# Routing 18 of 25 graph blocks during the last blocks, the rest beside the first expert tiles

**Profiler page.** One profiled execution on the slowest core, in us unless ns is written; L12 is line 12 of the kernel. 1 busy time (PEld: TensorE's weight loads), 2 busy tenths in 40 slices (PEclk: granted clock), 3 DMA queues, 4 the chain that ended last, 5 costly groups with the idle time before them and its releaser, 6 DMA issues.

```text
span 1421.5 us, 28692 instructions
## 1 busy us (share of the span) xinstructions
PE 1201.3 (85%) x6677; PEld 1015.0 (71%) x6678; DVE 848.0 (60%) x3007; ACT 645.1 (45%) x1969; POOL 795.2 (56%) x1060
## 2 busy tenths in 40 slices
PE   2004998998998999999998254999999999999798
PEld 1003887887887788788887144999999999998343
DVE  5999999999999899000000695344444344443796
ACT  5853555656656556566563000332323232323453
POOL 4874565665665566666751001676766777765122
PEclk7556999999999999999999577999999999999555
DMA  9976677676676656611110823122221222222883
GB/s 314 300 227 246 232 268 268 265 276 262 258 281 260 230 186 236 196 45 42 58 34 30 278 85 133 62 69 74 69 71 63 75 69 71 69 72 58 297 284 102
DMA packets 87468, 231.48 MB, mean 163 GB/s; under 512 B 22145, under 2 KB 34819, under 8 KB 87285
## 3 DMA queue, kind: packets, MB, share of 16 engines
q1 hardware_dynamic: 50401, 167.53, 32.5%
q0 software_dynamic: 26048, 43.47, 10.5%
q10 hardware_dynamic: 10964, 19.96, 4.0%
HBM read 116.42 MB, written 114.25 MB: 162 GB/s over the span
## 4 chain that ended last, share of the span: by engine, by line
PE 54%; DVE 33%; DMA 4%; issue 4%; POOL 2%; ACT 1%; DVEq 1%; SPq 0%; POOLq 0%; ACTq 0%
PE ps L1061 14%; PE ps L1069 14%; DVE mem L1142 12%; DVE mem L1146 12%; PE ps L983 5%; PE ps L969 5%; PE ps L971 5%; PE ps L1089 3%; PE ps L1091 3%; PE ps L1048 2%; DVE mem L1162 2%; DVE mem L1283 1%; DMA mem<-piece_carry,mem 1%; DMA mem<-in_edge_attr_dram 1%; DVE mem L1167 1%
## 5 line engine op out<-in xcount | busy, mean ns | idle before, releaser
L879 ACT ACTIVATE mem<-ps,mem 128x128 f32<-128x128 f32 x452 | 128.8, 368 | 374.8 <-PE ps L1061 374.8
L969 PE MATMUL ps<-mem 128*128 128x250 f32 x800 | 214.1, 391 | 27.2 <-ACT mem L769 25.7
L1061 PEld LDWEIGHTS ps<-mem 128*128 128x128 f32 x1808 | 221.8, 194 | 5.7
L1061 PE MATMUL ps<-mem 128*128 128x128 f32 x1808 | 222.2, 277 | 0.0
L1069 PE MATMUL ps<-mem 128*128 x904 | 213.8, 379 | 0.4 <-issue 0.4
L1142 DVE TENSOR_TENSOR_SCAN mem<-ps,mem 128x80 f32<-128x80 f32 x960 | 207.9, 303 | 0.3
L971 PE MATMUL ps<-mem 128*128 128x250 f32 x800 | 208.1, 383 | 0.0
L1146 DVE TENSOR_TENSOR_SCAN mem<-ps,mem 128x80 f32<-128x80 f32 x960 | 207.8, 308 | 0.0
L621 POOL DMA_INDIRECT expert_rows<-mem x113 | 138.2, 1223 | 113.3 <-DVE mem L1317 66.0
L969 PEld LDWEIGHTS ps<-mem 128*128 128x128 f32 x800 | 156.2, 198 | 47.5 <-ACT mem L769 27.4
L983 PE MATMUL ps<-mem 128*125 128x256 f32 x800 | 180.9, 379 | 0.7 <-ACT mem L769 0.7
(11 more groups left out here) (206 smaller groups left out, 1785.6 us busy)
## 6 DMA issues: line engine op xcount, KB each, us to landing
run_sum<-mem SPq DMA_DIRECT2D x40, 960.0 KB
run_max<-mem SPq DMA_DIRECT2D x40, 960.0 KB, 7.6
mem<-in_edge_attr_dram SPq DMA_DIRECT2D x36, 960.0 KB, 10.3
mem<-in_L_ffn_w_dram SPq DMA_DIRECT2D x32, 512.0 KB, 9.7
mem<-expert_rows SPq DMA_DIRECT2D x22, 512.0 KB, 6.0
x_rows<-mem ACTq DMA_DIRECT2D x25, 256.0 KB, 2.0
x_normed<-mem ACTq DMA_DIRECT2D x25, 256.0 KB, 2.8
mem<-in_x_dram ACTq DMA_DIRECT2D x24, 256.0 KB, 7.8
```

Of the source, the lines that this page charges most:

```text
L879: ins = act.activation(hT[b][:, c, :], bank(2 + b, c * P, (c + 1) * P), ACT.Relu, bias=eb1c[:, bass.ds(e, 1), c])
L969: pe.matmul(h, W1x[:, c, hc * P:(hc + 1) * P], XT[b][:, c, :], start=(c == 0), stop=False)
L1061: ins = pe.matmul(bank(2 + b, f * P, (f + 1) * P), w1now[b][:, c, f * P:(f + 1) * P], XgT[b][:, c, :], start=(c == 0), stop=(c == DC - 1))
```

**Timings so far.**

| what | value |
|---|---|
| median of three runs | 1420.55 us (1414.31 to 1423.67) |
| profiled execution | 1423.21 us, span 1421.5 us |
| TensorE busy (PE) | 1201.3 us, 85% |
| VectorE busy (DVE) | 848.0 us, 60% |
| ScalarE busy (ACT) | 645.1 us, 45% |
| GpSimd busy (POOL) | 795.2 us, 56% |
| DMA | 231.48 MB, 163 GB/s over the span |
| mean granted TensorE clock | 0.884 of full speed |

**Computes.**

```python
# graph layer: 6250 nodes of 256, 100000 edges of 96, sorted by dst
out1 = segment_sum(edge_attr, dst); out2 = segment_max(edge_attr, dst); out3 = out1 / max(cnt, 1)
xn = layernorm(x)
h = relu(concat([xn, out1, out2, out3, u[0]]) @ W1 + b1) @ W2 + b2
x1 = x + (h + xn)
# mixture of 16 experts, two for each node
x2 = layernorm(x1)
topk_vals, topk_idx = top_k(x2 @ gate_w + gate_b, 2)
topk_w = softmax(topk_vals)
expert_out = relu(x2 @ w1[e] + eb1[e]) @ w2[e] + eb2[e]      # w1: 256x512, w2: 512x256
y = x2 + sum(topk_w * expert_out[topk_idx])
out = x1 + layernorm(y) * gamma + beta
```

**Modification.** Blocks are computed in the same order, but x1 and x2 rows are stored in another place (`home`), so that the first 18 blocks computed come first in DRAM. After those 18 blocks VectorE ranks their tokens. For each expert, as many full tiles as its tokens fill become tiles 0 to 53 (and some beyond, by the counts); what is left over goes together with the tokens of the last 7 blocks into the tiles behind. One-hot matmuls of the 18 blocks stand between the layers of steps 20 to 23; those of the last 7 blocks stand behind the expert tiles 19 to 25, with counts behind tile 11. First expert weights are loaded for each tile into a ring of four instead of being held for all experts and copied by VectorE. Second weights are all loaded ahead. x1 rows for the last stage are all loaded beside tiles 8 to 21. KINDS is 86, SURE 54, OPEN 59, EARLY_GROUPS 18, LATE_GROUPS 7, OB 4.

```diff
@@ constants and places
-    OB = 5
+    OB = 4
+    HOT = 3
+    LATE_M = 7
+    EARLY_M = MACROS - LATE_M
+    LC, EC = 2 * LATE_M, 2 * EARLY_M
+    FULLS = EARLY_M * 2 * M // P
+    SURE = (EARLY_M * 2 * M - NX * (P - 1)) // P
+    KINDS = FULLS + NX
+    OPEN = SLOT_TILES - SURE
+    EARLY_GROUPS, LATE_GROUPS = 2 * EC // OB, 2 * LC // OB
+    w1now = [a.take(DC, FF) for _ in range(4)]
+    FX1 = [a.take(2 * (m1 - m0), D) for m0, m1 in BATCHES]
@@ sync
-            with sp.Fori(EARLY, NX) as e:
-                expert_weights(e)
-            sp.wait_ge(dve_free, 1)
-            sp.dma_start(eb2bc, ...)
+            for e in range(NX):
+                sp.dma_start(w2all[:, e], ew2[e].rearrange("(c p) d -> p c d", p=P)).then_inc(w_loaded, 16)
+            def first_weights(i, h, q):
+                if not isinstance(i, int) or i >= 4:
+                    hold(sp, h1_psum, i - 3)
+                e = sp.value_load(texp[0:1, bass.ds(i, 1)], min_val=0, max_val=NX - 1)
+                sp.dma_start(w1now[q], ew1[bass.ds(e, 1)].rearrange("e (c p) f -> p (e c) f", p=P)).then_inc(w1_got[q], 16)
+            sp.wait_ge(texp_ready, 1)
+            sp.wait_ge(hot_used, HOT + EARLY_GROUPS)
+            for i in range(4):
+                first_weights(i, 0, i)
+            sp.wait_ge(h_psum, MACROS * HC)
+            sp.dma_start(eb2bc, ...).then_inc(eb2_loaded, 16)
+            for i in range(4, 28):
+                first_weights(i, i // 4, i % 4)
+                if i == 8:
+                    sp.wait_ge(logits_out, MACROS + 1)
+                    sp.wait_ge(x1_st, (MACROS + 1) * 16)
+                    sp.wait_ge(x2_st, (MACROS + 1) * 16)
+                if 8 <= i < 8 + len(BATCHES):
+                    load_x1(i - 8)
+            in_fours(sp, 52, first_weights, first=28)
+            sp.wait_ge(texp_ready, 2)
+            in_fours(sp, SLOT_TILES, first_weights, first=52)
@@ gpsimd
-            add_rows(MACROS - 1)
-            norm2(MACROS - 1)
-            pool.wait_ge(x2_st, (MACROS + 1) * 16)
-            pool.wait_ge(slots_ready, 1)
-            pool.wait_ge(dve_free, 1)
+            pool.wait_ge(x2_st, (EARLY_M + 1) * 16)
+            pool.wait_ge(slots_ready, 1)
             next_from(0, 0, 0)
+            for i in range(2):
+                slot_rows(i, i // 2, i % 2, EARLY_M * 2 * P)
+                next_from(*after(i, i // 2, i % 2))
+            add_rows(MACROS - 1)
+            for i in range(2, 4):
+                slot_rows(i, i // 2, i % 2, EARLY_M * 2 * P)
+                next_from(*after(i, i // 2, i % 2))
+            norm2(MACROS - 1)
...
@@ tensor
+            def early_slots(lo, hi):
+                for n in range(lo, hi):
+                    pe.wait_ge(oh_ready, n + 1)
+                    for m in range(OB):
+                        ins = pe.matmul(bank(7, SLOTS_AT, SLOTS_AT + KINDS), OL[n % HOT][:, m, :], OH[n % HOT][:, m, :],
+                                        start=(n == 0 and m == 0), stop=(n == EARLY_GROUPS - 1 and m == OB - 1))
+                    ins.then_inc(hot_used, 1)
-            in_pairs(pe, MACROS, gnn_step, ahead=1, first=2)
+            in_pairs(pe, EARLY_M + 2, gnn_step, first=2)
+            gnn_step(20, 10, 0, amid1=lambda: early_counts(0), amid2=lambda: early_counts(1))
+            gnn_step(21, 10, 1, amid2=lambda: early_slots(0, 2))
+            gnn_step(22, 11, 0, lambda: early_slots(2, 5), lambda: early_slots(5, 8), lambda: early_slots(8, 11))
+            gnn_step(23, 11, 1, lambda: early_slots(11, 14), lambda: early_slots(14, 17), lambda: early_slots(17, 18))
+            gnn_step(24, 12, 0)
             router(MACROS - 2)
-            turn_x2(MACROS - 1)
-            router(MACROS - 1)
...
             pe.wait_ge(slots_ready, 1)
             pe.wait_ge(texp_ready, 1)
-            pe.wait_ge(w_loaded, 2 * NX * 16)
+            pe.wait_ge(w_loaded, NX * 16)
+            pe.wait_ge(logits_out, MACROS)
...
-                pe.wait_ge(w1_staged, i + 1)
+                pe.wait_ge(w1_got[q], (h + 1) * 16)
...
+            for i in range(28):
+                expert_step(i, i // 4, i % 4)
+                if i == 1:
+                    turn_x2(MACROS - 1, 4)
+                elif i == 2:
+                    router(MACROS - 1, 5)
+                elif i == 11:
+                    late_counts()
+                elif i == 18:
+                    moved_slots()
+                elif 19 <= i < 19 + LATE_GROUPS:
+                    late_slots(i - 19)
+            in_fours(pe, 52, expert_step, first=28)
+            pe.wait_ge(texp_ready, 2)
+            in_fours(pe, SLOT_TILES, expert_step, ahead=2, first=52)
@@ vector (routing of the early tokens ahead of the tiles, that of the late ones in pieces behind tiles)
+            def hot_rows(n, per, c0, kinds, low, high, lo, hi):
+                for m in range(OB):
+                    kk, j = divmod(n * OB + m, per)
+                    st.mark(dve.tensor_scalar(low[n % HOT][:, m, :], numbers[0:NT], lo[:, kk, j:j + 1], None, ALU.is_equal))
+                    st.mark(dve.scalar_tensor_tensor(out=high[n % HOT][:, m, :], in0=numbers[0:NT, 0:kinds], scalar=hi[:, kk, j:j + 1],
+                                                     in1=code[:, kk, c0 + j:c0 + j + 1].to_broadcast([NT, kinds]), op0=ALU.is_equal, op1=ALU.mult))
+                st.wait()
+                dve.sem_inc(oh_ready, 1)
-            dve.wait_ge(logits_out, MACROS + 1)
+            dve.wait_ge(logits_out, EARLY_M + 1)
...
+            for n in range(EARLY_GROUPS):
+                dve.wait_ge(hot_used, n + 1)
+                hot_rows(n, EC, LC, KINDS, OL, OH, loq, hiq)
...
-                    stage_w1(*after(i, g, b, 2))
                     take_slots(*after(i, g, b, 2))
...
+            for i in range(30):
+                expert_step(i, i // 2, i % 2)
+                if i == 5:
+                    late_first()
...
+                elif 17 <= i < 17 + LATE_GROUPS:
+                    late_hot(i - 17)
+                elif i == 26:
+                    choice_weights()
+                elif i == 27:
+                    late_tables()
```

More of the change, by code:

```diff
@@ L80, in in_pairs, with in_fours, after4 @@
         body(i, i // 2, i % 2)
+def in_fours(eng, n, body, ahead=0, first=0):
+    fours = (n - ahead) // 4
+    with eng.Fori(first // 4, fours) as h:
+        for q in range(4):
+            body(h * 4 + q, h, q)
+    for i in range(4 * fours, n):
+        body(i, i // 4, i % 4)
+def after4(i, h, q, n=1):
+    return i + n, h + (q + n) // 4, (q + n) % 4
 def after(i, g, b, n=1):
@@ L276, in gnn_moe_kernel @@
[L276 to L282, removed]
+        a = Area(mem, WORK_END, TOTAL)
+        OL = [a.take(OB, P, parts=NT) for _ in range(HOT)]
+        OH = [a.take(OB, KINDS, parts=NT) for _ in range(HOT)]
+        a = Area(mem, WORK_END, TOTAL)
+        w1now = [a.take(DC, FF) for _ in range(4)]
@@ new lines, in gnn_moe_kernel @@
+        a = Area(mem, KEPT, W2_AT)
+        XG = [a.take(D) for _ in range(2)]
+        v0 = a.take(2, TILES, parts=NT)
+        ioe, cA, cL, totp, nf, Ii, Ie, n128, e128, jump, rho, n2, I2, I2F, B2, X2 = (a.take(NX, parts=NT) for _ in range(16))
+        extra = a.take(1, parts=NT)
+        V1 = a.take(KINDS)
+        VT = a.take(P, parts=KINDS)
+        Sel = a.take(OPEN, parts=KINDS)
+        M16, R16 = (a.take(NX, parts=KINDS) for _ in range(2))
+        tbase, tau = (a.take(1, parts=KINDS) for _ in range(2))
@@ new lines, in gnn_moe_kernel @@
+        at = a.at
+        Oa, Ob, Rk = (a.take(EC, NX, parts=NT) for _ in range(3))
+        both, cum, keepm, rank = (a.take(NX, EC, parts=NT) for _ in range(4))
+        hiq, loq = (a.take(2, EC, parts=NT) for _ in range(2))
+        tcmp = a.take(SURE, NX, parts=1)
+        tsum = a.take(SURE, parts=1)
+        a = Area(mem, at, W2_AT)
+        OaL, ObL, RkL = (a.take(LC, NX, parts=NT) for _ in range(3))
+        bothL, cumL, keepL, rankL = (a.take(NX, LC, parts=NT) for _ in range(4))
+        hiqL, loqL = (a.take(2, LC, parts=NT) for _ in range(2))
@@ L283, in gnn_moe_kernel @@
+        tcmpL = a.take(OPEN, NX, parts=1)
+        tsumL, tsumF = (a.take(OPEN, parts=1) for _ in range(2))
+        OLL = [a.take(OB, P, parts=NT) for _ in range(HOT)]
+        OHL = [a.take(OB, OPEN, parts=NT) for _ in range(HOT)]
+        a = Area(mem, W_AT, WORK)
+        eb2bc = a.take(NX, D)
+        a.take(2, P)
         XgT = [a.take(DC, P) for _ in range(2)]
-        w1now = [a.take(DC, FF) for _ in range(2)]
         hT = [a.take(FC, P) for _ in range(2)]
         YO = [a.take(D) for _ in range(2)]
-        eb2bc = a.take(NX, D)
@@ L288, in gnn_moe_kernel @@
-        FX1 = [a.take(CB, D) for _ in range(DEEP)]
-        a = Area(mem, ROUTE_END, TOTAL)
+        a = Area(mem, WORK, WORK_END)
+        FX1 = [a.take(2 * (m1 - m0), D) for m0, m1 in BATCHES]
+        a = Area(mem, W2_AT, A1)
         FY = [[a.take(CB, D) for _ in range(2)] for _ in range(DEEP)]
@@ L856, in _ @@
             gnn_step(1, 0, 1)
```

(196 more changed lines are left out.)

276 lines of the change are left out of this document (128 added, 148 removed).

**Forecast.** A chain of dependent steps between blocks and tiles, not an engine's throughput, was taken as the bound. Gain 107 - 20 - 8 - 5 - 4 = 70 us, with 5 us charged for traffic: 1355 us, range 1333 to 1384.

**Effect.** Change in run time: -5.1%.

The changed kernel takes 1348.09 us (median of four runs, 1344.68 to 1352.38) against 1421.92 us for the kernel before beside it: a ratio of 0.9487, 95% interval 0.9465 to 0.9510. The profiled execution's span is 1346.0 us, 75.5 us less than before.

What follows compares the result with a forecast made beforehand.

Steps and rivals of the forecast that it cites:

- The gap: Between last graph block and first expert tile: 106.8 us of nearly idle TensorE goes, some 4 us remain for biases and last logits.
- Early one-hot matmuls: 72 matmuls moved into block steps where TensorE is already full: 0.27 us each, adding 20 us.
- Late one-hot matmuls: 28 matmuls for the last blocks, routed beside the expert tiles: at most 8 us added.
- Counting matmuls: Counts for both the early and late parts of the routing: about 5 us added, an estimate.
- The traffic: First weights loaded per tile, 206 GB/s, about 340 for 14 tiles with residual loads, just over the 315 reached: 5 us charged.
- The way to the slower side: In the tiles, gathers land as late as 8.11 us: 4.75 us a tile, about 1470 us; slower by over 1%: 0.04.
- The last stage: After the expert tiles, paced by TensorE at a clock of 0.50: stays as it is.

**Why the prediction was right, and where a term was off.**

The prediction said 1355 us, 1333 to 1384; the time is 1348.09 us. The main cause was the one it named: the time between the last graph block and the expert tiles, 106.8 us, was a chain of dependent steps (rank on VectorE, one-hot rows, matmuls, gathers), and the change runs that chain while TensorE still computes blocks. The run that shows it kept everything else of the change and started the routing of the early tokens only after the last block's logits: 1422.94 us, a ratio of 1.0005 to the kernel before (0.9993 to 1.0017). Loading weights per tile, dropping VectorE's copies and routing the late tokens beside the tiles together are therefore worth nothing by themselves here: that run had a gap 16.1 us shorter and tiles 17.7 us longer than the kernel before. By the code they make the overlap possible (first weights of all experts do not fit beside the blocks), but the overlap without them was not tried.

Point by point:

- The gap. It was to shrink from 106.8 us to about 4; it shrank to 1.5, from the end of the last second layer to the first transposes. The prediction took 884.21 us, the end of the 106.8, for the first tile's transposes; they are the second tile's. The first tile's start at 881.04 us, with a wait of 2.51 us between, so the time that could be won is the same.
- Early one-hot matmuls, put at 20 us on the path. Doubling them cost 16.7 us, 0.23 us each, so they are on the path one for one. The step was mis-sized by some 3 us. The 0.27 us each was read from a group of ten passes that stands alone behind a wait, start and end included. Inside a group, passes at full clock start 0.112 us apart, in the old ones of 113 columns as in the new ones of 86, and a one-hot matmul is two passes.

The kernel before, in its one-hot stretch: one such group on TensorE's timeline (L1283 makes the one-hot rows), then the stretch by engine (columns in the order window, length, PE, PEld, DVE, ACT, POOL, clock, DMA share, GB/s):

```profile
842.84 1.37 PE L1034 MATMUL ps<-mem 125*128 125x113 f32 x10 [0.60 <-DVE mem L1283]
...
829.00:868.00 39.00, 29.66 (x190) 26.55 (x190) 37.63 (x115) 0.00 (x0) 0.00 (x0) 0.88 0.00 0
```

There VectorE set the pace, busy 37.63 of 39 us, and from the fifth group of ten on TensorE waited for it ahead of each. What left the gap is VectorE's time; what came into the block steps is TensorE's share of it.

- Late one-hot matmuls, at most 8 us. They show as 0.83 us behind each of seven tiles, 5.8 us.

The chain of the changed kernel, one count and one late group (L1124 a counting matmul, L1136 late one-hots):

```profile
849.10 0.38 PE ps L1124 x2
...
881.53 0.83 PE ps L1136 x8
```

- Counting matmuls, 5 us. The block step that took the early ones is 2.1 us longer (26.59 in place of 24.46), and the late ones take 1.2 us with the step that turns the moved tiles: 3.3 us in all.
- The traffic, charged 5 us. With an eighth of the first weights loaded per tile the kernel took 1344.77 us, 3.3 us less, with overlapping intervals. The steady tile stayed at TensorE's pace. The way to the slower side, gathers landing as late as 8.11 us throughout, did not come: between 790 and 1240 us TensorE waited 0.7 us for gathers in all.

TensorE's waits in that stretch of the changed kernel (line, what it waited for: us in all, times, longest; the 0.7 us behind L867 lie ahead of the first tile):

```profile
PE ps L1166 <- issue: 2.2, 5, 0.6
...
PE ps L1158 <- issue: 1.4, 4, 0.4
PE ps L1144 <- issue: 0.8, 1, 0.8
PE ps L1144 <- DMA mem<-x_normed,mem: 0.7, 2, 0.6
PE ps L1144 <- ACT mem L867: 0.7, 1, 0.7
...
PE ps L1166 <- ACT mem L924: 0.4, 1, 0.4
```

- The last stage, said to stay: 111.9 us after the last tile's last matmul, 112.4 before.

The forecast gain was 65 us; that of the profiled executions is 75.5 and that of the medians 73.8. In the groups of the balance the forecast was 103 us for the gap, 23 given back in the block steps (20 of one-hots and about 3 of the counts) and 15 in the tiles (8, 2 and 5). Measured were 105.3, 18.6 and 15.4. So the gap was sized well and the block steps were 4.4 us too dear. That the tiles' sum fits is partly luck, as the terms measured in them, told below, are other ones.

Another 3.7 us were there at step 19 of the blocks already, ahead of all moved matmuls. No run explains them. The changed kernel in two profiled executions, and its variants with an eighth of the weights and with doubled one-hots, all end that step at 650.4 to 652.5 us; the kernel before and the one with the routing put behind the blocks end it at 655.5 and 655.6. So some 4 us of the gain come in a way that is not shown.

The tiles, from the second tile's transposes (kernel before) or the first two tiles' (changed kernel) to the last matmul; window, length, PE, clock, DMA share, GB/s:

```profile
884.21:1309.12 424.91, 424.47 (x2936) 0.99 0.22 71
```

```profile
793.79:1234.12 440.33, 434.72 (x3015) 1.00 0.65 212
```

Of the 15.4 us between them, late one-hots take 5.8, counts and moved tiles 1.2 and the last block's turn and router 1.2. TensorE's waits are 5.6 us in place of 0.4. The last 2.0 us lie in the tiles' own passes; 0.7 of these are the first tile's transposes, which in the kernel before stand ahead of the window, and the rest the trace does not assign.

TensorE's clock bears on the run with the routing put behind the blocks more than on the gain itself. In that run the granted clock was 0.50 (1.2 GHz) from 800 to 860 us and the 72 one-hot matmuls took 34.28 us; inside full block steps at 1.00 (2.4 GHz) the same matmuls cost 16.7 us. In the kernel before, the clock of the one-hot stretch was 0.88 in the mean, and VectorE set the pace. The Trainium skill (TensorE: Matmul & The Clock Gate, Part 1: The HAM clock gate) says that half rate is the default state and that activity releases it. The full clock of the busy block steps agrees, and so does the low clock in the waits of that run ahead of 820 us. Its one-hot matmuls do not: TensorE was busy with them for 34.27 us without a wait, and the clock stayed at 0.50. Why it stayed is open, and what a full clock would have saved there was not tried.

**What to carry to other kernels.**

A strict hand-over between two stages can cost what its chain of dependent steps lasts, not what one engine is busy in it: here a gap of 106.8 us shrank to 1.5, for 18.6 us more in the blocks and 15.4 in the tiles. Route the part that is known first, give it places that the rest cannot change (full tiles of 128), and let the remainder join behind them. Price the moved work in the stretch where it lands, from passes inside a running group: the 72 one-hot matmuls, moved into steps where TensorE was full, cost 16.7 us, their whole duration at the clock of 1.00 granted there.

**What the runs showed of the hardware that was not expected.**

GpSimd's issue of a scatter grew shorter. Between 900 and 1200 us of the kernel before, it ranged from 998 to 1426 ns; in the changed kernel, which has no VectorE copies of first weights, from 1001 to 1004 ns between 930 and 1200 us. First the kernel before, then the changed one (min, median and max of one instruction in ns, first and last start):

```profile
L621 POOL DMA_INDIRECT expert_rows<-mem x80: 998/1101/1426, 901.8 to 1197.2; - x80
```

```profile
L664 POOL DMA_INDIRECT expert_rows<-mem x72: 1001/1001/1004, 930.5 to 1196.9; - x72
```

The timeline of the kernel before shows a long issue beginning beside such a copy (start, duration, engine, operation); GpSimd first, VectorE second:

```profile
1102.94 1.50 POOL L615 DMA_INDIRECT mem<-x_normed,mem  x1 [0.16 <-issue]
...
1106.15 1.00 POOL L615 DMA_INDIRECT mem<-x_normed,mem  x1 [0.16 <-issue]
```

```profile
1102.88 0.69 DVE L1310 COPY mem<-mem 128x1024 f32 x1 [0.53 <-issue]
...
1107.49 0.69 DVE L1310 COPY mem<-mem 128x1024 f32 x1 [0.80 <-issue]
```

The gather issue that starts 0.06 us after the start of a 0.69 us copy takes 1.50 us, the one with no copy beside it 1.00. The whole stretch from 900 to 1300 us bears this out: of the scatter issues, the 104 that began during a copy took 1.08 to 1.43 us, longer the more of the copy was left, and the other three 1.00; of the gather issues, one began during a copy, and the other 105 took 0.99 to 1.01 us. The Trainium skill (SBUF — State Buffer, SBUF: two separate sides) says that an fp32 copy within SBUF on VectorE locks GpSimd out of a shared port, so that it cannot write descriptors; the traces fit that, but no run put the copies back alone, and GpSimd was not the limit of the tiles: in the changed kernel TensorE waited 0.7 us for gathers in all.

The last stage keeps TensorE at a clock of 0.50 although it is busy 52.4 of 56.0 us there, as the one-hot matmuls put behind the blocks did in 34.27 busy us. Nothing that was run here tells why.
